# One semaphore ahead of the scan, and x added from SBUF, in a two-layer network with a 128-step recurrence

**Trace summary.** One profiled execution on the slowest core, in us unless ns is written; L12 is line 12 of the kernel. 1 busy time (PEld: TensorE's weight loads), 2 busy tenths in 40 slices (PEclk: granted clock), 3 DMA queues, 4 the chain that ended last, 5 costly groups with the idle time before them and its releaser, 6 DMA issues.

```text
span 235.1 us, 9859 instructions
## 1 busy us (share of the span) xinstructions
PE 228.8 (97%) x3569; PEld 197.6 (84%) x3569; DVE 193.7 (82%) x1172; ACT 165.5 (70%) x835; POOL 6.7 (3%) x18
## 2 busy tenths in 40 slices
PE   8999999999999999999999999999999999999995
PEld 8988888888888888888888887888888887888895
DVE  3878889999988898888988898888888897878883
ACT  4767887876768776877768775877668776576752
POOL 5310000000000000000000000000000000000000
PEclk9999999999999999999999999999999999999999
DMA  6920000000000000000000000000000000000000
GB/s 205 372 82 7 3 0 4 3 4 1 3 25 1 3 4 4 22 3 4 4 22 4 3 3 3 25 3 4 0 25 6 3 0 3 26 3 1 4 25 22
DMA packets 3369, 5.52 MB, mean 23 GB/s; under 512 B 558, under 2 KB 2138, under 8 KB 3322
## 3 DMA queue, kind: packets, MB, share of 16 engines
q1 hardware_dynamic: 3314, 4.90, 6.1%
q10 hardware_dynamic: 8, 0.01, 0.0%
HBM read 3.85 MB, written 1.05 MB: 21 GB/s over the span
## 4 chain that ended last, share of the span: by engine, by line
PE 91%; DVE 4%; issue 2%; ACT 1%; DVEq 0%
PE RH L1591 14%; PE RH L1198 8%; PE O L1111 8%; PE F L1089 8%; PE Z L1198 7%; PE O L1028 6%; PE F L1095 2%; PE Z L1239 2%; PE RH L1197 2%; PE RH L1235 2%; PE RH L1050 2%; PE Z L1224 2%; PE Z L1213 2%; PE Z L1197 2%; PE O L1004 1%
## 5 line engine op out<-in xcount | busy, mean ns | idle before, releaser
L1591 PEld LDWEIGHTS RH<-state,whh_neg 128*128 128x128 f32 x256 | 38.1, 188 | 18.7 <-ACT factors L485 8.0
L1591 PE MATMUL RH<-state,whh_neg 128*128 128x16 f32 x256 | 46.4, 257 | 1.2
L516 ACT ACTIVATE RH<-RH 128x16 f32<-128x16 f32 x128 | 21.5, 168 | 28.6 <-PE RH L1198 24.6
L945 DVE TENSOR_TENSOR_SCAN parts<-factors,state 128x32 f16<-128x32 f32 x128 | 28.8, 225 | 14.2 <-DVE state L940 1.5
L481 ACT ACTIVATE r_early<-O 128x16 f32<-128x16 f32 x127 | 23.4, 184 | 23.4 <-PE O L1028 19.6
L940 DVE SCALAR_TENSOR_TENSOR state<-r_early,state 128x16 f32<-128x16 f32 x128 | 22.6, 177 | 10.9 <-ACT r_early L481 9.5
L511 ACT ACTIVATE keep<-z_sb 128x16 f32<-128x16 f32 x128 | 28.2, 220 | 2.3
L960 DVE TENSOR_TENSOR m_lo_part<-m 128x16 f16<-128x16 f32 x128 | 22.4, 175 | 4.4
L485 ACT ACTIVATE factors<-RH 128x16 f32<-128x16 f32 x128 | 23.8, 186 | 3.0
L1198 PE MATMUL RH<-parts,gru_hi 128*128 128x16 f16 x128 | 23.3, 182 | 0.5 <-DVE parts L945 0.5
L958 DVE TENSOR_TENSOR m<-keep,RH 128x16 f32<-128x16 f32 x128 | 21.9, 171 | 2.3 <-ACT RH L516 1.3
(11 more groups left out here) (310 smaller groups left out, 958.4 us busy)
## 6 DMA issues: line engine op xcount, KB each, us to landing
w_sb<-w SPq DMA_DIRECT2D x2, 512.0 KB, 5.6
outT<-res SPq DMA_DIRECT2D x7, 128.0 KB, 1.9
xs_sb<-xsT SPq DMA_DIRECT2D x1, 640.0 KB, 7.3
ffn_sb<-ffn SPq DMA_DIRECT2D x2, 256.0 KB, 3.7
first_sb<-first SPq DMA_DIRECT2D x1, 279.0 KB, 3.1
second_sb<-second SPq DMA_DIRECT2D x1, 256.0 KB, 4.7
xs_sb<-xsT SPq DMA_DIRECT2D x1, 256.0 KB, 5.0
gru_sb<-gru SPq DMA_DIRECT2D x1, 256.0 KB, 5.2
```

The lines of the kernel that those rows point to most:

```text
L945: nc.vector.tensor_tensor_scan(parts[:, p].rearrange("p b s -> p (b s)"), factors[:, p].rearrange("p b s -> p (b s)"), state[:, old].rearr ...
L1591: mm(c_out, whh_neg[:], state[:, slot(step), :, 1], start=False, stop=False, skip_group_check=True)
```

**Old kernel.**

| what | value |
|---|---|
| time, median of 3 runs | 237.51 us (237.18 to 238.22) |
| the profiled execution | 236.89 us, its span 235.1 us |
| TensorE (PE) busy | 228.8 us, 97% of the span |
| VectorE (DVE) busy | 193.7 us, 82% |
| ScalarE (ACT) busy | 165.5 us, 70% |
| GpSimd (POOL) busy | 6.7 us, 3% |
| granted TensorE clock | full in every stretch |
| scan instruction on VectorE | 128 times, median 225 ns, starts from 13.0 to 226.5 us |
| chain that ended last | PE 91%, DVE 4%, issue 2%, ACT 1% |
| ahead of the first x1 sum (line 564, at 11.54 us) | VectorE idle 0.43 us, for TensorE's outputs (line 1298) |

**Task.**

```python
def _L0_cond_ref(x, u, v, b, W, fc_bias):       # low-rank side term, then gelu
    z1 = jnp.einsum('bfi,bir->bfr', x, v[:, 0]) / inch
    z = jnp.einsum('bfr,bor->bfo', z1, u[:, 0]) / r
    return jax.nn.gelu(jnp.einsum('bfi,oi->bfo', x, W) + fc_bias + z + b, approximate=False)

def _L0_ffn_ref(x, W1, b1, W2, b2):             # weights quantized to -1, 0, 1
    h = jax.nn.relu(jnp.einsum('bsd,fd->bsf', x, _quantize(W1)) + b1)
    return jnp.einsum('bsf,df->bsd', h, _quantize(W2)) + b2

def step(H, xs):                                # _L1_cond_ref: a scan over the 128 tokens
    xz, xr, xh = xs
    Z = jax.nn.sigmoid(xz + H @ Whz.T + bhz)
    R = jax.nn.sigmoid(xr + H @ Whr.T + bhr)
    H_tilda = jnp.tanh(xh + R * H @ Whh.T + bhh)
    H_new = Z * H + (1.0 - Z) * H_tilda
    return (H_new, H_new @ Whq.T + bhq)

# _L1_ffn_ref: 32 small experts, each token takes the one with the highest router logit
x = x + _L0_ffn_ref(_L0_cond_ref(x, side, side, cond[:, None, :], W, fc_bias), W1, b1, W2, b2)
x = x + _L1_ffn_ref(_L1_cond_ref(x, cond, ...), ...)
```

**Modification.**

- The r factor (ScalarE) and `-r*h` (VectorE) now count up one semaphore, `scan_in`; the scan and TensorE's product with `whh_neg` wait once for it instead of once for each of two.
- ScalarE reads the first layer's outputs with the bias from PSUM into a new tile `drawn` (`x1_draw`), between `keep` and tanh; VectorE adds x from SBUF (`x1_sum`), in the middle blocks in two halves behind the new h of steps 6 and 7, where one instruction with PSUM stood between zh and its low part. In the first block it moves from ahead of the low part of step 12 to behind the new h. TensorE waits for `x1_drawn` where it next writes that bank.
- The conversions of the ternary weights to 16 bits move from ScalarE to GpSimd.
- Ahead of the first step the gates' bias products come earlier, the first outputs directly behind the first hidden products, and the low-rank products behind them; two products of block 1 move into steps 1 and 3, one pair of outputs of block 1 behind step 11.
- Of the passes whose results nobody reads, three go from steps 0, 1 and 3, two from step 5 and two from step 11 of the first block.
- In the last block the high part of y is read in step 10 ahead of `keep` instead of behind tanh of step 9.

```diff
--- before.py
+++ after.py
...
@@ -263,9 +264,8 @@
         exp_hid_mm, exp_hi, exp_lo, exp_out_mm, res_made, out_sent = (sem(n) for n in
             ("exp_hid_mm", "exp_hi", "exp_lo", "exp_out_mm", "res_made", "out_sent"))
         r_mm, z_mm, cand_mm = sem("r_mm"), sem("z_mm"), sem("cand_mm")
-        r_made, z_made, keep_made, cand_made, h_made = (sem(n) for n in
-            ("r_made", "z_made", "keep_made", "cand_made", "h_made"))
-        rh_hi = sem("rh_hi")
+        z_made, keep_made, cand_made, h_made = (sem(n) for n in ("z_made", "keep_made", "cand_made", "h_made"))
+        scan_in, x1_drawn = sem("scan_in"), sem("x1_drawn")
         zh_full, m_full = sem("zh_full"), sem("m_full")
         early_mm, early_made, slots_set = sem("early_mm"), sem("early_made"), sem("slots_set")
         whh_neg_made = sem("whh_neg_made")
@@ -344,6 +344,10 @@
                 pool.wait_ge(bias_step, 2 * i)
                 t_s(b2part[at, i, :], bias_res[at, i - 1, :], 0.0, None, ALU.add).then_inc(bias_step, 1)
             pool.wait_ge(bias_step, 5)
+            for w in range(2):
+                pool.wait_ge(wq_made, 2 * w + 2)
+                t_s(wq16[:, w, :], wq[:, w, :], 0.0, None, ALU.add).then_inc(wq16_made, 1)
+                pool.wait_ge(wq16_made, w + 1)
 
             pool.wait_ge(b1_rows, 48)
             nc.gpsimd.memset(b2part[B1_ROW:128, :, :], 0.0).then_inc(b1_cleared, 1)
@@ -387,6 +391,11 @@
                 if c >= 4:
                     act.wait_ge(exp_out_mm, q * NE + c - 3)
                 nc.scalar.activation(hid_hi[:, c % 4, :], F_bank[c % 2][:, 0:N], ACT.Relu).then_inc(exp_hi, 1)
+
+            def x1_draw(n):
+                act.wait_ge(ffn_out_mm, n)
+                nc.scalar.activation(drawn[:], O_bank[:, 0:N], ACT.Identity,
+                                     bias=vec[:, V_B2:V_B2 + 1]).then_inc(x1_drawn, 1)
 
             def x1_high(n):
                 act.wait_ge(x1_made, 2 * n + 1)
@@ -459,9 +468,6 @@
                 first_relu(0, j)
             act.wait_ge(gru_x_in, 16)
             nc.scalar.copy(gru_hi[:, GATES:WHQ, :], gru_sb[:, GATES:WHQ, :]).then_inc(gru_hi_made, 1)
-            for w in range(2):
-                act.wait_ge(wq_made, 2 * w + 2)
-                nc.scalar.copy(wq16[:, w, :], wq[:, w, :]).then_inc(wq16_made, 1)
             x1_first_high(0)
 
             for k in range(K):
@@ -482,7 +488,7 @@
                     act.wait_ge(r_mm, step + 1)
                     if step == 0:
                         act.wait_ge(slots_set, 1)
-                    nc.scalar.activation(factors[:, p, :, 1], r_in, ACT.Sigmoid).then_inc(r_made, 1)
+                    nc.scalar.activation(factors[:, p, :, 1], r_in, ACT.Sigmoid).then_inc(scan_in, 1)
                     act.wait_ge(z_mm, step + 1)
                     nc.scalar.activation(z_sb[:, p, :], z_in, ACT.Sigmoid).then_inc(z_made, 1)
 
...
@@ -507,9 +513,13 @@
                     if k == K - 2 and t == 11:
                         nc.scalar.activation(bhq_all[:], idle[:], ACT.Identity,
                                              bias=vec[:, V_BHQ:V_BHQ + 1]).then_inc(bhq_made, 1)
+                    if last and t == 10:
+                        last_y_high(0)
                     act.wait_ge(z_made, step + 1)
                     nc.scalar.activation(keep[:, p, :], z_sb[:, p, :], ACT.Copy, bias=1.0,
                                          scale=-1.0).then_inc(keep_made, 1)
+                    if feed and t == (12 if k == 0 else 6):
+                        x1_draw(k + 1)
 
                     act.wait_ge(cand_mm, step + 1)
                     c_io = RH_bank[par][:, N + t * B:N + (t + 1) * B]
@@ -533,8 +543,6 @@
                         y_high(k - 1)
                     if experts and t == (3 if last else 5):
                         turned_masks(k - 1)
-                    if last and t == 9:
-                        last_y_high(0)
                     if last and t == 11:
                         last_turned(0)
                     if experts and t in hidden_at:
@@ -553,10 +561,11 @@
             def of(half):
                 return slice(half * 128, half * 128 + 128)
 
-            def x1_evacuate(n):
-                dve.wait_ge(ffn_out_mm, n)
-                nc.vector.scalar_tensor_tensor(out=x1[:, cols(n)], in0=O_bank[:, 0:N], scalar=vec[:, V_B2:V_B2 + 1],
-                                               in1=xs(n), op0=ALU.add, op1=ALU.add).then_inc(x1_made, 2)
+            def x1_sum(n, half=None):
+                dve.wait_ge(x1_drawn, n)
+                at = slice(0, N) if half is None else of(half)
+                nc.vector.tensor_tensor(x1[:, cols(n)][:, at], drawn[:, at], xs(n)[:, at],
+                                        ALU.add).then_inc(x1_made, 2 if half is None else 1)
 
             def x1_first(half):
                 dve.wait_ge(first_out_mm, NF * half + NF)
@@ -817,10 +826,10 @@
                         w2_low(t - 8)
                 if t == 12:
                     if ahead:
+                        twice_gelu(2, 0)
+                    else:
                         dve.wait_ge(xs_next_in, 16)
-                        x1_evacuate(1)
-                    else:
-                        twice_gelu(2, 0)
+                        x1_sum(1)
                 if t == 13:
                     if ahead:
                         w1_low(2, 0)
@@ -860,12 +869,15 @@
                     best_places(k - 1, 1)
                 if t == 4 and not ahead:
                     first_places(k - 1)
-                if k == 1 and 5 <= t < 8 and not ahead:
-                    w2_low(t)
-                if t == 6 and ahead:
-                    if k == 2:
+                if k == 1 and t == 5 and not ahead:
+                    w2_low(5)
+                if k == 1 and t == 6 and ahead:
+                    w2_low(6)
+                    w2_low(7)
+                if t in (6, 7) and not ahead:
+                    if k == 2 and t == 6:
                         dve.wait_ge(xs_in, 16)
-                    x1_evacuate(k + 1)
+                    x1_sum(k + 1, t - 6)
                 if 7 <= t < 15 and ahead:
                     expert_low(k - 1, t - 7)
                 if t in (8, 9) and not ahead:
@@ -938,10 +950,9 @@
                     dve.wait_ge(early_made, step + 1)
                     dve.wait_ge(h_made, step + 1)
                     nc.vector.scalar_tensor_tensor(out=state[:, old, :, 1], in0=r_early[:, p, :], scalar=-1.0, in1=h_old,
-                                                   op0=ALU.mult, op1=ALU.mult).then_inc(rh_hi, 1)
-
-                    dve.wait_ge(r_made, step + 1)
-                    dve.wait_ge(rh_hi, step + 1)
+                                                   op0=ALU.mult, op1=ALU.mult).then_inc(scan_in, 1)
+
+                    dve.wait_ge(scan_in, 2 * step + 2)
                     nc.vector.tensor_tensor_scan(parts[:, p].rearrange("p b s -> p (b s)"),
                                                  factors[:, p].rearrange("p b s -> p (b s)"),
                                                  state[:, old].rearrange("p b s -> p (b s)"), 0.0,
@@ -1098,7 +1109,7 @@
             def expert_bias2(q, parts=(0, 1, 2)):
                 pe.wait_ge(masks_made, q + 1)
                 if q < K - 2:
-                    pe.wait_ge(x1_made, 2 * q + 5)
+                    pe.wait_ge(x1_drawn, q + 2)
                 for i in parts:
                     mm(O_bank[:, 0:N], b2part[:, i, :], mask[:], start=(i == 0), stop=False)
 
@@ -1271,14 +1282,16 @@
             pe.wait_ge(select_made, 1)
             pe.wait_ge(pre_rows_made, 2)
             pre_add_bias(0, done=True)
-            warm_up(4)
+            pe.wait_ge(gbias_step, 3)
+            for gate in range(GATES):
+                project_bias(0, gate, gate < 2)
             pe.wait_ge(thr_made, 2)
             gamma(1)
             warm_up(WARM_LATER)
             pe.wait_ge(gru_h_in, 16)
             h0 = vec[:, V_COND:V_COND + B]
             for gate in range(2):
-                mm(projection(0, gate)[:, 0:B], gru_sb[:, WHR + gate, :], h0, start=True, stop=False,
+                mm(projection(0, gate)[:, 0:B], gru_sb[:, WHR + gate, :], h0, start=False, stop=False,
                    skip_group_check=True)
 
             def first_hidden(half, j):
@@ -1301,16 +1314,11 @@
             pe.wait_ge(g_made, 2)
             for j in range(NF):
                 first_hidden(0, j)
-            pe.wait_ge(gbias_step, 3)
-            for gate in range(GATES):
-                project_bias(0, gate, False)
+            for j in range(NF):
+                first_out(0, j)
             pe.wait_ge(xs_next_in, 16)
             for half in range(2):
                 low_rank(1, half)
-            for j in range(NF):
-                first_out(0, j)
-            pre_add_bias(1, start=True)
-            pre_full(1, slice(0, 128))
             pe.wait_ge(gru_x_in, 16)
             pe.wait_ge(x1_made, 1)
```

(22 more changed lines are left out.)

**Predicted.** The scan was taken to bound the kernel, its 128 steps a loop of latencies through TensorE, ScalarE and VectorE. 237.5 - 4.5 (waits) - 0.4 (x) - 0.5 (start) = 232.1 us; predicted 232 us, 229.5 to 236.4 us in 8 of 10 cases.

**Outcome.** New time over old: 0.956, so faster.

The changed kernel took 227.35 us (227.22 to 227.64) against 237.87 us for the kernel before on the same chip: a ratio of 0.956 with a 95% interval of 0.953 to 0.959. The span fell from 235.1 to 225.4 us, and the granted TensorE clock was full in both profiles.

A forecast was written before the change was run, and what follows sets the result against it.

The forecast's parts named there:

- a second wait ahead of the scan: Ahead of each step's scan: two waits in a row cost about 0.06 of the 0.10 us gap, 7.7 us over 128 steps.
- the part about x: Seventh step of a block: sum from x moves off VectorE's evacuation, ScalarE's draw delays tanh by about half; 0.4 us gained.
- The discount for TensorE: At line 1591's weight product, TensorE just in time, must fit 1.59 us; busier steps give back less, 4.5 not 7.7 us.
- The start: Before the first step: VectorE idles 0.43 us for first outputs behind three bias and two low-rank products; 0.5 us gained.
- The other side: 0.10 us belongs to the scan, TensorE holds 1.65 us steps, ScalarE's draw costs 0.3 us a block: 238.5 us; no own chance.

**Why the prediction was wrong.**

The prediction was faster, 232 us, with a range of 229.5 to 236.4 us. The direction and the main mechanism, a second wait ahead of the scan, were right. The size of that term was not, the part about x brought nothing, and the time lies 2 us below the range.

**The main cause, and the size that was off.** The main cause of the outcome is the second wait ahead of the scan, which waited once for ScalarE's r factor and once for VectorE's own product `-r*h`. With the one semaphore alone put into the kernel before, the time was 227.06 us against 236.63 us, 9.6 us less; with the one semaphore alone taken out of the changed kernel, it was 236.05 us. The prediction put 0.06 us of the 0.10 us gap between the end of that product and the start of the scan down to it, 7.7 us over 128 steps, and then counted 4.5 us only, because TensorE would have no room to follow. The median of the gap fell from 0.103 to 0.036 us, which is 8.6 us over 128 steps, and the median distance between the starts of neighbouring scans from 1.65 to 1.58 us. So the term was sized too small twice: by about 0.9 us in the gap (7.7 instead of 8.6 us), and by the 3.2 us taken off for TensorE. What the rest of the 9.6 us is, about 1 us, was not taken apart.

**The discount for TensorE was the step that failed.** The prediction took it as a bound that TensorE reaches its product with `whh_neg`, the weight product, just in time; no row sized the 3.2 us that it took off for that. In the step that it read, TensorE was waiting in that place as well: the weight product started 0.17 us behind the matmul ahead of it (110.67 to 110.84) and not 0.11 us, as such matmuls do when nothing holds them, for it was held by the same two waits. When the scan came earlier, the weight product moved along, and its distance from the matmul ahead of it fell from 0.16 to 0.11 us (medians over all steps). So in most steps TensorE has no pause left there, but that does not hold the step: the candidate's product, which stands behind the weight product on TensorE, waits for the scan's end, and its median start is 0.06 us behind that end in both kernels. With the one semaphore alone put into the kernel before, and all passes whose results nobody reads kept, the median distance between scans was 1.58 us too, so there was room for them as well. The room was small. With the one semaphore of the changed kernel waited for twice by TensorE alone, the weight product came 0.11 us behind the scan's start instead of 0.06 us, the candidate's product 0.10 us behind the scan's end, the step grew by 0.03 us, and the kernel took 231.34 us.

**Why two waits cost what they cost.** In these traces the scan and the weight product each carry one wait; the one listed second is an instruction of its own ahead of it. The kernel before has it on VectorE's and on TensorE's sequencer (count, then the shortest, median and longest duration in ns, first and last start in us):

```profile
L944 DVEq EVENT_SEMAPHORE  x128: 21/21/21, 13.0 to 226.4; - x128
```

```profile
L1587 PEldq EVENT_SEMAPHORE  x128: 51/51/51, 13.0 to 226.4; - x128
```

In the trace (medians over the steps), VectorE's wait instruction starts 0.04 us behind the end of the product that it waits for and takes 0.02 us, and the scan starts 0.04 us behind its end. With one wait the scan itself starts 0.04 us behind the product. So a wait that stands apart and is the last to be met costs its own 0.02 us and another 0.04 us, about 0.07 us in all, and it did so on VectorE with either one semaphore or two (235.48 us with two waits for the one semaphore on VectorE alone). A second wait ahead of the scan of the changed kernel, for a factor that comes early, left the gap at 0.03 us and the time at 228.26 us. The Trainium skill, "Perfetto Trace Analysis", section "Identifying Dependency Chains", says that an instruction that waits for several engines may have EventSemaphore instructions put in front of it with the further conditions. The traces agree: 256 instructions left the program with the two waits a step. The same page, section "DVE / Act Engine Instruction", has the sequencer decode an instruction, push it into a wait queue and go on to the next one. By that, an instruction behind a separate wait on the sequencer is pushed only once that wait is met, which agrees with the second 0.04 us, but no trace here shows the queue itself: this part is argued and not shown.

**The x moves, forecast at 0.4 us, brought nothing.** The prediction said that ScalarE's draw (its reading of the first layer's outputs from PSUM) would delay tanh by half of what VectorE's evacuation, one instruction that read them and added x, had cost; half of its 0.1 us in six blocks is 0.3 us, not 0.4 us. The draw took 0.47 us and held tanh back by about 0.18 us (100.42 instead of 100.24), and the block's seventh step, in which all this stands, stayed at 1.78 us; with the evacuation on VectorE it was 1.77 us, with the semaphores merged and without. The cost changed engines.

**The start, forecast at 0.5 us, gave little at its place and nothing clear in the time.** The prediction saw VectorE idle for 0.43 us, waiting for TensorE's first outputs, and took the work ahead of them for the cause; its 0.5 us is more than that idle time. The last two outputs also need the second half of the ternary weights from VectorE. Before, those ended at 10.55 us, and the sum of x1 started 0.99 us later; in the changed kernel it is 0.87 us (9.96 to 10.83). First the kernel before, then the changed one:

```profile
10.07 0.48 DVE L716 SCALAR_TENSOR_TENSOR wq<-ffn_sb,thr,below 128x256 f32<-128x256 f32 x1
...
11.54 0.35 DVE L564 SCALAR_TENSOR_TENSOR x<-O,first_sb 128x128 f32<-128x128 f32 x1 [0.43 <-PE O L1298]
```

```profile
9.48 0.48 DVE L725 SCALAR_TENSOR_TENSOR wq<-ffn_sb,thr,below 128x256 f32<-128x256 f32 x1
...
10.83 0.35 DVE L573 SCALAR_TENSOR_TENSOR x<-O,first_sb 128x128 f32<-128x128 f32 x1 [0.39 <-PE O L1311]
```

This distance is 0.87 us in all five traces with the new order, and 0.99 and 1.22 us in the two with the old one, so the order gave 0.1 to 0.35 us here. Of the 0.78 us by which the first scan is earlier, 0.59 us lie ahead of that, as the weights were ready earlier. Most of it goes with the inputs: ScalarE could start on the second input at 5.87 us instead of 6.31 us, and over all the runs that start varied from 5.71 to 6.31 us, in either order. All that is not the semaphore, taken together, moved the time by 0.6 us of 236.6 (the changed kernel with the two semaphores back, 236.05 us), with an interval that holds no change at all.

**The other side.** The strongest way to a slower kernel was that the 0.10 us belonged to the scan instruction itself. That is not so: the same instruction starts 0.04 us behind its input with one wait, where it started 0.10 us behind it with two.

**What to carry to other kernels.**

In a loop that runs through several engines, look at the gap between the end of the instruction that comes last and the start of the one that waits for it, and compare it with gaps behind a single wait; here 0.07 us too much, 128 times, was most of 4% of the kernel. Let both producers count up one semaphore and wait once for the sum, or put the wait that is met last on the instruction itself and the one that is met early apart (here the wait listed first stayed on the instruction; turning the order of the kernel before's two waits was not tried, and its two producers end within a few ns of each other in the median step). A TensorE that is 97% busy but held by the same wait was not a bound here. Before taking it for one, ask what holds its own next matmul.

**What was not expected of the hardware.**

Waiting twice costs TensorE as well. With two waits on TensorE alone for the changed kernel's one semaphore, its product with `whh_neg` started 0.11 us behind the scan's start instead of 0.06 us, and the kernel took 231.34 us although VectorE waited once. The costs of the two engines do not add up; VectorE's alone made the median distance between scans 1.65 us, TensorE's alone 1.61 us, both together 1.65 us, where one wait on each gives 1.58 us.

A few steps, from scan to scan, in every trace are 0.15 to 0.4 us longer than the rest, at places that differ from kernel to kernel (before: 2.02 us in the fifth block and 2.00 us in the seventh, where the changed kernel has 1.57 and 1.58 us; changed: 1.85 us in the first block and 1.81 us in the seventh, where the kernel before has 1.65 and 1.64 us). The traces show where in VectorE's stream the time goes. One of the long steps before, and one of the changed kernel:

```profile
144.31 0.23 DVE L945 TENSOR_TENSOR_SCAN parts<-factors,state 128x32 f16<-128x32 f32 x1 [0.47 <-DVE state L940]
```

```profile
188.07 0.42 DVE L653 SCALAR_TENSOR_TENSOR hid_lo<-F,hid_hi 128x256 f16<-128x256 f32 x1 [0.21 <-issue]
```

The scan's last wait had been met 0.41 us before it started, and ahead of the other instruction VectorE waited for nothing that the profile shows. Counted from the first instruction of VectorE in the trace, its wait instructions included, the four idle times lie ahead of instructions 960 and 1344 before (0.41 and 0.40 us), and 192 and 1216 in the changed kernel (0.26 and 0.21 us). Each of these numbers is 64 more than a multiple of 128. The other five traces have such idle times too, of 0.21 to 0.40 us, at 192, 448, 1088, 1216 or 1344, and not at every number of that row. A kernel with a wait more in each step has other work at these numbers, so its long steps lie elsewhere. Why VectorE pauses there was not tried and stays open.
